# A recommender's attention kernel: the copies of embeddings behind the relu, twin transfers issued by SP, the last weighing on Pool and DVE, and a hint at the loops' jump

## The chip, the cores and the metric

The kernel runs on one core of a Trainium2 chip. Its engines are the tensor engine (PE, with its weight loads shown apart as PEld), VectorE (DVE), ScalarE (ACT), GpSimd (POOL) and SyncE (SP), which only issues transfers. The metric is the device time in microseconds of one execution, as the median of some runs. All data is fp32.

## The reference

For 16384 examples, 26 embedding rows of 64 numbers each are gathered from tables. Three attention layers with two heads run over the 26 fields of every example, a small dense network runs beside them, and one logit per example comes out:

```python
def _interacting_layer(att, wq, wk, wv, wres):
    q, k, v = (split_heads(einsum('bfe,eo->bfo', att, w)) for w in (wq, wk, wv))
    attn = softmax(einsum('hbik,hbjk->hbij', q, k), axis=-1)
    out = merge_heads(einsum('hbij,hbjd->hbid', attn, v)) + einsum('bfe,eo->bfo', att, wres)
    return relu(out)

logit = relu(X @ lin_W + lin_b)
emb = emb_tables[arange(26), sparse_idx]          # (16384, 26, 64)
att = emb
for l in range(3): att = _interacting_layer(att, Wq[l], Wk[l], Wv[l], Wres[l])
h = relu(concat([X[:, 26:], emb_flat]) @ dnn_W1 + dnn_b1)
h = relu(h @ dnn_W2 + dnn_b2)                     # 256, then 128 wide
y = sigmoid(logit + concat([att_flat, h]) @ out_W)
```

The part `att_flat @ out_W` is the "weighing" that the change moves: each of the 26 x 64 attention outputs of an example times its own weight, and all of that summed.

## The kernel before

An iteration handles 256 examples as 128 pairs; there are 64 iterations. The two examples of a pair lie in partitions 0 to 63 and 64 to 127, one embedding element to a partition. A unit of work is one layer for a chunk of 16 pairs, so that an iteration has 24 units: 8 chunks for each of 3 layers. The pairs' columns of a unit are 16 x 26 = 416.

**Slots.** Every engine but POOL runs through the same list of slots, 24 to an iteration (`over_slots`, L172). The body of the loop holds slots 10 to 33; slot 24 to 33 is slot 0 to 9 of the next iteration. In slot s, PE makes queries and keys for unit s+7 (L315, L318), values for unit s+1 (L333), the residual and the attention output of unit s (L345, L368), and the scores of unit s+5 (L382). DVE follows the scores with the row maximum and subtraction (L567, L569), and in the same slot turns the exponentials of unit s+4 into transposed probabilities (L576 to L586). ACT makes the exponentials (L455), copies queries and keys and values out of PSUM (L462, L468), and ends a unit with the relu that writes `x` (L537). PE cannot start the next slot's L315 before that relu, since a layer reads what the layer before wrote 8 units ago; and it cannot write new scores before DVE's subtraction of the ones before.

**Embeddings.** POOL gathers the rows of an iteration two ahead: 52 indirect transfers in 7 groups, the first six of 8 and the last of 4 (L288), behind an addition that makes the indices (L279). It starts when SP has loaded the indices, which SP issues in slot 10 (L238), behind the two sets of four transfers of that slot (L220, L232) and behind the transfers of slot 9 (L250, L254), whose first waits for DVE's sigmoid. In slots 10 to 16, at the end of each, PE transposes one group (L396), and ACT copies it twice, to `by_field` (L481) and to `x0` (L482). In ACT's program the two copies stand ahead of the slot's relu. After the copies of slot 14, and in slot 17, ACT also issues four transfers each that bring `by_field` into the form that the dense network wants, the "twins" (L494, L502). The dense network's matmuls (L416) lie in slots 17 to 30.

**The weighing.** In slot 24 PE runs 26 matmuls over the finished `x` (L355), ACT copies their result in slot 32 (L527), and PE adds it to the logit there (L438).

**Order.** Each engine's program is written by hand as slots, with semaphores between engines. Transfers issued by one engine go out in its program's order. SP's program in an even slot is: wait for the queries and keys, issue four transfers of `k_bd` (L220), wait for the transposed probabilities, issue four of `pt_bd` (L232).

Of the kernel before, what the change touches and what calls it, by code (L numbers as in the profile page):

```python
# [7 lines left out]
HEADS, LAYERS, HIDDEN1, HIDDEN2 = 2, 3, 256, 128  # L8
# [22 lines left out]
EARLY_TWINS = 8  # L31
PRODUCTS = 2 * (TWINS + 1)
DNN_SLOT, PER_SLOT = 17, 2
H1_SLOT, L2_SLOT, H2_SLOT = 7, 8, 9
ATT_SLOT, FINAL_SLOT, SIGMOID_SLOT = 0, 8, 9
# [6 lines left out]
def interacting_attention_recommender(nc, table, idx, offs, xt, wq, wk, wv, wr, w1, b1, w2, b2,  # L42
# [8 lines left out]
    with ctx:  # L51
        def sb(name, shape, dt=fp32):
            return ctx.enter_context(nc.sbuf_tensor(name, shape, dt))
# [17 lines left out]
        ow_att_in = sb("ow_att_in", [PE_ROWS, FIELDS])  # L71
        ow_att_sb = sb("ow_att_sb", [PE_ROWS, FIELDS, FP])
# [49 lines left out]
        ow_att_ready = sem("ow_att_ready")  # L122
# [21 lines left out]
        att_done, att_ready = sem("att_done"), sem("att_ready")  # L144
# [10 lines left out]
        cleared, sp_cleared, act_cleared, pe_cleared = (sem(n) for n in ("cleared", "sp_cleared", "act_cleared", "pe_cleared"))  # L155
# [33 lines left out]
        def _(sp):  # L189
# [5 lines left out]
            sp.wait_ge(w_zeroed, 3)  # L195
            for e, half in enumerate(halves):
                sp.dma_start(w1_emb[half, :, :], w1[DENSE:, :].rearrange("(i t f) o -> t f i o", t=2, f=EMB)[e]).then_inc(dnn_w_loaded, 16)
                sp.dma_start(ow_att_in[half, :], ow_att).then_inc(ow_att_loaded, 16)
# [11 lines left out]
            def slot(it, s):  # L210
# [22 lines left out]

                i, there = turn(it, s, TURN, ahead=2)
# [28 lines left out]
        def _(pool):  # L263
            pool.memset(ow_att_sb[:, :, :], 0.0).then_inc(w_zeroed, 1)
# [8 lines left out]
            def gather(it, first):  # L273
# [19 lines left out]
            gather(0, True)  # L293
            with pool.Fori(1, ITERATIONS) as it:
                gather(it, False)

        @block.tensor
        def _(pe):
# [3 lines left out]
            def slot(it, s):  # L302
# [44 lines left out]

                i, there = turn(it, s, ATT_SLOT, ahead=-1)  # L350
                if there:
                    wait(pe, x_ready, (i + 1) * UNITS)
                    pe.wait_ge(ow_att_ready, 2)
                    for f in range(FIELDS):
                        last = pe.matmul(t_ps[quads[f % 4], 0, 0:PAIRS], ow_att_sb[:, f, :],  # L355
                                         x[:, :, :, f].rearrange("p c n -> p (c n)"),
                                         start=f < 4, stop=f >= FIELDS - 4, skip_group_check=True)
                    last.then_inc(att_done, 1)
# [74 lines left out]
                if there:  # L433
                    wait(pe, att_ready, i + 1)
# [13 lines left out]
        def _(act):  # L448
            act.wait_ge(buf_zeroed, 7)

            def slot(it, s):
# [18 lines left out]


# [12 lines left out]


                i, there = turn(it, s, EMBED_SLOT + EARLY_TWINS // 2, ahead=1)
                if there:
                    wait(act, x0_ready, i * GROUPS + EARLY_TWINS // 2)
                    act.sem_inc(act_cleared, 1)
                    wait(act, dnn_done, i)  # L490
                    act.sem_inc(act_cleared, 1)
                    for e, half in enumerate(halves):
                        for t in range(2):
                            act.dma_start(x_dnn[halves[t], 0:EARLY_TWINS, e, :],  # L494
                                          by_field[half, t:2 * EARLY_TWINS:2, :]).then_inc(early_loaded, 16)
                i, there = turn(it, s, EMBED_SLOT + GROUPS, ahead=1)
                if there:
                    wait(act, x0_ready, (i + 1) * GROUPS)
                    act.sem_inc(act_cleared, 1)
                    for e, half in enumerate(halves):  # L500
                        for t in range(2):
                            act.dma_start(x_dnn[halves[t], EARLY_TWINS:, e, :],  # L502
                                          by_field[half, 2 * EARLY_TWINS + t::2, :]).then_inc(late_loaded, 16)

                i, there = turn(it, s, H1_SLOT)
                if there:
                    wait(act, dnn_done, i + 1)
                    act.wait_ge(dnn_w_loaded, DNN_LOADS)
                    for half in range(2):
                        last = act.activation(h1[:, half, :, :].rearrange("p e n -> p (e n)"),  # L510
                                              d_ps[:, 0, half * EXAMPLES:(half + 1) * EXAMPLES],
                                              ACT.Relu, bias=b1_sb[:, half:half + 1])
                    last.then_inc(h1_ready, 1)
                    if isinstance(i, int) and i == 0:
                        act.wait_ge(w_zeroed, 3)
                        act.wait_ge(ow_att_loaded, 32)
                        for e, half in enumerate(halves):
                            act.activation(ow_att_sb[half, :, e:e + 1], ow_att_in[half, :].unsqueeze(2), ACT.Copy).then_inc(ow_att_ready, 1)
                i, there = turn(it, s, H2_SLOT)
                if there:  # L520
                    wait(act, l2_done, i + 1)
                    act.activation(h2[:, :, :].rearrange("p e n -> p (e n)"), d_ps[:, 0, 0:EXAMPLES], ACT.Relu,
                                   bias=b2_sb[:, 0:1]).then_inc(h2_ready, 1)
                i, there = turn(it, s, FINAL_SLOT, ahead=-1)
                if there:
                    wait(act, att_done, i + 1)
                    act.activation(att_sb[:, :], t_ps[:, 0, 0:PAIRS], ACT.Copy).then_inc(att_ready, 1)  # L527
                i, there = turn(it, s, SIGMOID_SLOT, ahead=-1)
                if there:
                    wait(act, final_done, i + 1)  # L530
                    act.activation(lin[:, :], t_ps[0:2, 0, 2 * PAIRS:3 * PAIRS], ACT.Relu, bias=lb_sb[:, 0:1]).then_inc(lin_ready, 1)

                i, u, n, there = unit(it, s)
                if there:
                    l, c = divmod(u, CHUNKS)
                    wait(act, o_done, n + 1)
                    act.activation(x[:, c, :, 0:FIELDS], o_ps[:, 0, 0:COLS].rearrange("p (n f) -> p n f", f=FIELDS), ACT.Relu).then_inc(x_ready, 1)  # L537
# [9 lines left out]
        def _(dve):  # L547
# [9 lines left out]
            dve.tensor_reduce(pick[:, :], ident[:, :].rearrange("p (q r) -> p r q", r=FP)[:, 0:2, :], AX, ALU.add).then_inc(pick_ready, 1)  # L557

            dve.sem_inc(logit_ready, 1)
            wide = [PE_ROWS, TILES, FIELDS]  # L560
# [74 lines left out]
```

## Time and profile before

| | before |
|---|---|
| median of 3 runs | 9071.03 us (9065.57 to 9110.9) |
| the profiled execution | 9070.68 us |
| its span | 9068.9 us |
| PE busy | 7694.8 us (85%) |
| DVE busy | 5070.8 us (56%) |
| ACT busy | 4197.5 us (46%) |
| POOL busy | 3205.2 us (35%) |
| granted PE clock, mean | 0.944 |

The span runs from the first instruction's start to the last one's end. Busy shares are taken over the whole span; what an engine waits for is told by the waits, and only the waits of the engine that sets the pace cost time. Slots of the loop's body are found in the timeline by PE's L315, which begins each of them.

### The profile page before, as it was taken

The page shows a single profiled execution, that of the slowest core. Times are in us where ns is not written, and L with a number is a line of the kernel's source. Part 1 is how long each engine was busy: PE and PEld are TensorE (multiplying, and loading weights), DVE is VectorE, ACT ScalarE, POOL GpSimd, SP SyncE. Part 2 cuts the span into 40 slices and gives each one's busy share as a digit, 9 for nine tenths or more (in the row PEclk, how much of TensorE's full clock was granted, in tenths as well). Part 3 has the DMA queues.
Part 4 walks back from the last instruction along what each step waited for, and adds up shares of the span by engine and source line. Part 5 has one row for each costly group of instructions (what it writes and reads, how often), then busy time and mean ns, then how long its engine had stood idle before and what let it go on. Part 6 is the DMA issues. An engine that isn't in the chain of part 4 may idle for free.

```text
span 9068.9 us, 407058 instructions
## 1 busy us (share of the span) xinstructions
PE 7694.8 (85%) x175360; PEld 4974.0 (55%) x175360; DVE 5070.8 (56%) x9416; ACT 4197.5 (46%) x7427; POOL 3205.2 (35%) x3401
## 2 busy tenths in 40 slices
PE   5888888888888888888888888888888888888888
PEld 3555555555555555555555555555555555555555
DVE  4555555555555555555555555555555555555555
ACT  3444444444444444444444444444444444444444
POOL 6243342433423324334243242332433424334230
PEclk9999999999999999999999999999999999999999
DMA  4444444444445445445454444444444444444454
GB/s 99 103 113 106 110 114 103 112 106 109 113 100 115 108 105 116 104 107 113 103 114 112 105 113 101 112 110 106 113 106 112 111 105 113 106 109 112 102 115 91
DMA packets 741693, 981.23 MB, mean 108 GB/s; under 512 B 173610, under 2 KB 588599, under 8 KB 740151
## 3 DMA queue, kind: packets, MB, share of 16 engines
q1 hardware_dynamic: 412470, 737.70, 34.6%
q0 software_dynamic: 106496, 109.26, 5.9%
q10 hardware_dynamic: 221184, 109.08, 5.8%
q8 instruction: 1532, 25.10, 1.2%
q14 instruction: 11, 0.08, 0.0%
HBM read 116.47 MB, written 0.07 MB: 13 GB/s over the span
## 4 chain that ended last, share of the span: by engine, by line
PE 75%; issue 7%; ACT 6%; DMA 4%; ACTq 4%; SPq 3%; POOL 1%; DVE 0%; POOLq 0%; DVEq 0%
PE qk_ps L315 14%; PE o_ps L368 13%; PE s_ps L382 12%; PE o_ps L345 11%; PE d_ps L416 8%; PE v_ps L333 8%; PE t_ps L355 3%; DMA k_bd<-qk_sb 3%; ACTq L494 3%; PE t_ps L396 3%; SPq L220 3%; ACT x L537 2%; ACT by_field L481 2%; ACT x L482 1%; ACT qk_sb L462 1%
## 5 line engine op out<-in xcount | busy, mean ns | idle before, releaser
L288 POOL DMA_INDIRECT rows<-in_table,idx_now x3328 | 3182.6, 956 | 1057.6 <-issue 990.4
L567 DVE TENSOR_REDUCE row_max<-s_ps 128x16 f32<-128x416 f32 x1536 | 908.7, 592 | 3686.3 <-PE s_ps L382 3629.9
L315 PE MATMUL qk_ps<-x,w_k 64*64 64x416 f32 x6144 | 1522.1, 571 | 1224.9 <-ACT x L537 938.7
L368 PEld LDWEIGHTS o_ps<-pt_bd,v_sb 128*32 128x32 f32 x49152 | 1138.5, 112 | 1124.5 <-issue 878.7
L462 ACT ACTIVATE qk_sb<-qk_ps 128x832 f32<-128x832 f32 x1536 | 1324.4, 862 | 683.0 <-PE qk_ps L318 625.6
L279 POOL TENSOR_TENSOR idx_now<-idx_in,offs_sb 128x52 int32<-128x52 int32 x64 | 21.1, 330 | 4540.6 <-DMA idx_in<-in_idx 4537.8
L455 ACT ACTIVATE e_sb<-e_sb 128x416 f32<-128x416 f32 x1536 | 848.1, 552 | 1513.9 <-DVE e_sb L569 1500.9
L318 PE MATMUL qk_ps<-x,w_q 64*64 64x416 f32 x6144 | 1529.7, 575 | 0.0
L368 PE MATMUL o_ps<-pt_bd,v_sb 128*32 128x104 f32 x49152 | 1501.3, 261 | 21.7 <-DMA pt_bd<-pt_sb 9.7
L333 PEld LDWEIGHTS v_ps<-w_v,x 64*64 64x64 f32 x49152 | 1150.8, 146 | 637.8 <-issue 631.4
L345 PE MATMUL o_ps<-x,w_r 64*64 64x416 f32 x6144 | 1488.8, 562 | 1.4 <-ACT x L537 1.0
L382 PE MATMUL s_ps<-k_bd,qk_sb 128*32 128x104 f32 x49152 | 1421.5, 254 | 55.9 <-DMA k_bd<-qk_sb 53.1
L537 ACT ACTIVATE x<-o_ps 128x416 f32<-128x416 f32 x1536 | 803.1, 523 | 1228.2 <-PE o_ps L368 820.3
L382 PEld LDWEIGHTS s_ps<-k_bd,qk_sb 128*32 128x32 f32 x49152 | 1178.2, 110 | 99.2 <-DMA k_bd<-qk_sb 83.9
L315 PEld LDWEIGHTS qk_ps<-x,w_k 64*64 64x64 f32 x6144 | 323.9, 135 | 1655.9 <-issue 1655.9
L586 DVE STREAM_TRANSPOSE pt_sb<-p_sb 128x512 f32<-128x512 f32 x1536 | 1093.0, 712 | 93.2
L333 PE MATMUL v_ps<-w_v,x 64*64 64x64 f32 x49152 | 1109.2, 231 | 0.6 <-issue 0.6
L416 PE MATMUL d_ps<-x_dnn,w_emb 128*128 128x256 f32 x3328 | 960.6, 408 | 0.0
L581 DVE TENSOR_TENSOR p_sb<-e_sb,row_inv 128x416 f32<-128x416 f32 x1536 | 912.3, 594 | 58.6
L569 DVE TENSOR_TENSOR e_sb<-s_ps,row_max 128x416 f32<-128x416 f32 x1536 | 908.3, 591 | 52.3
L468 ACT ACTIVATE v_sb<-v_ps 128x512 f32<-128x512 f32 x1536 | 911.2, 593 | 14.9 <-PE v_ps L333 10.3
L576 DVE TENSOR_REDUCE row_sum<-e_sb 128x16 f32<-128x416 f32 x1536 | 883.5, 575 | 0.0
(44 smaller groups left out, 3683.3 us busy)
## 6 DMA issues: line engine op xcount, KB each, us to landing
pt_bd<-pt_sb SPq DMA_DIRECT2D x3072, 128.0 KB
k_bd<-qk_sb SPq DMA_DIRECT2D x3072, 104.0 KB
x_dnn<-by_field ACTq DMA_DIRECT2D x256, 256.0 KB
rows<-in_table,idx_now POOLq DMA_INDIRECT x3328
x_dnn<-by_field ACTq DMA_DIRECT2D x256, 160.0 KB
x_all<-in_xt SPq DMA_DIRECT2D x64, 39.0 KB
idx_in<-in_idx SPq DMA_DIRECT2D x65, 26.0 KB, 3.1
w_emb<-in_w SPq DMA_DIRECT2D x2, 832.0 KB
```

Source lines behind the costliest of these rows:

```text
L288: pool.indirect_dma_start(out=rows[:, f, half], out_offset=None, in_=table, in_offset=bass.IndirectOffsetOnAxis(ap=idx_now[:, 2 * f + e:2 ...
L315: pe.matmul(qk_ps[halves[1 - e], 1, 0:COLS], w_k[half, l, :], src[half, c, :, 0:FIELDS], start=True, stop=True)
L318: last = pe.matmul(qk_ps[half, 0, 0:COLS], w_q[half, l, :], src[half, c, :, 0:FIELDS], start=True, stop=True)
L333: last = pe.matmul(v_ps[halves[r], e, g * EMB:(g + 1) * EMB], src[half, c, 4 * g + 2 * r:4 * g + 2 * r + 2, :], w_v[half, l, :], start=Tru ...
L345: pe.matmul(o_ps[half, 0, 0:COLS], w_r[half, l, :], src[half, c, :, 0:FIELDS], start=True, stop=False, skip_group_check=True)
L368: last = pe.matmul(o_ps[quads[b], 0, g * QCOLS:(g + 1) * QCOLS], v_sb[u % VSLOTS][:, e, g, HD * h:HD * h + HD], pt_bd[u // 2 % 2][:, :, u ...
L382: last = pe.matmul(s_ps[quads[a], 0, g * QCOLS:(g + 1) * QCOLS], queries, k_bd[u // 2 % 2][:, :, u % 2, p * FIELDS:(p + 1) * FIELDS], star ...
L416: last = pe.matmul(into, w1_emb[:, t, hidden], x_dnn[:, t, :, :].rearrange("p e n -> p (e n)"), start=t == 0, stop=False)
L462: act.activation(qk_sb[:, u % QSLOTS, :, :], qk_ps[:, :, 0:COLS], ACT.Copy).then_inc(qk_ready, 1)
L537: act.activation(x[:, c, :, 0:FIELDS], o_ps[:, 0, 0:COLS].rearrange("p (n f) -> p n f", f=FIELDS), ACT.Relu).then_inc(x_ready, 1)
L581: dve.tensor_tensor(p_sb[:, :, 0:FIELDS], e[:, :, :], row_inv[:, :].unsqueeze(2).to_broadcast(wide), ALU.mult).then_inc(p_ready, 1)
L586: dve.transpose(pt_sb[u // 2 % 2][:, u % 2, :, :], p_sb[:, :, :]).then_inc(pt_done, 1)
```

## The change

Five things are changed.

1. In ACT's slot the order is now: exponentials, queries and keys, values, the dense network's and the sigmoid's steps, the relu, and behind it the two copies of embeddings.
2. The twins are issued by SP in slots 15 and 17, no longer by ACT in slots 14 and 17.
3. PE's 26 matmuls of slot 24 and ACT's copy are gone. POOL multiplies each of the last layer's 8 chunks of `x` by the weights into one of two buffers (`weigh`), between the groups of its gathers: chunk 0 ahead of group 4, chunks 1 and 2 ahead of group 5, chunk 3 ahead of group 6, and chunks 4 to 7 behind them. DVE sums chunk c over the fields in slot 20+c, behind that slot's transpose.
4. New waits come with it: POOL waits for the chunk's relu and for DVE's sum of two chunks before, DVE for POOL's product, and ACT's relu of the first layer for the product that reads the `x` it overwrites.
5. The loops of PE, ACT, DVE and SP carry a hint at their jump back.

```diff
-            with eng.Fori(0, ITERATIONS - 1) as it:
+            with nc.Fori(0, ITERATIONS - 1, engines=bass.OrderedEngineSet([eng.engine]), hint_back_edge=True) as it:
...
+WEIGH_BEFORE = {4: (0,), 5: (1, 2), 6: (3,)}
...
+            def weigh(it, c):
+                wait(pool, x_ready, it * UNITS + ((LAYERS - 1) * CHUNKS + c + 1))
+                pool.wait_ge(ow_att_loaded, 32)
+                wait(pool, att_done, it * CHUNKS + (c + 1))
+                pool.sem_inc(cleared, 1)
+                pool.tensor_tensor(weighed[c % 2][:, :, :], x[:, c, :, 0:FIELDS],
+                                   ow_att_sb[:, :].unsqueeze(1).to_broadcast([PE_ROWS, CHUNK, FIELDS]),
+                                   ALU.mult).then_inc(weighed_done, 1)
+                pool.wait_ge(weighed_done, it * CHUNKS + (c + 1))
+                pool.sem_inc(cleared, 1)
...
                 for g in range(GROUPS):
+                    if weighing:
+                        for c in WEIGH_BEFORE.get(g, ()):
+                            weigh(it - 2, c)
...
-            with pool.Fori(1, ITERATIONS) as it:
-                gather(it, False)
+            gather(1, False, False)
+            with pool.Fori(2, ITERATIONS) as it:
+                gather(it, False, True)
+                for c in range(4, CHUNKS):
+                    weigh(it - 2, c)
+            for it in range(ITERATIONS - 2, ITERATIONS):
+                for c in range(CHUNKS):
+                    weigh(it, c)
...
 (DVE, behind the slot's transpose; WEIGH = 4)
+                i, u, n, there = unit(it, s - WEIGH)
+                if there and u >= (LAYERS - 1) * CHUNKS:
+                    c = u % CHUNKS
+                    wait(dve, weighed_done, i * CHUNKS + (c + 1))
+                    if c == 0:
+                        wait(dve, final_done, i)
+                    dve.tensor_reduce(att_sb[:, c * CHUNK:(c + 1) * CHUNK], weighed[c % 2][:, :, :], AX, ALU.add).then_inc(att_done, 1)
...
 (ACT, the relu, now ahead of the copies)
+                    if l == 0 and not (isinstance(i, int) and i == 0):
+                        wait(act, weighed_done, (i - 1) * CHUNKS + (c + 1))
+                    act.activation(x[:, c, :, 0:FIELDS], o_ps[:, 0, 0:COLS].rearrange("p (n f) -> p n f", f=FIELDS), ACT.Relu).then_inc(x_ready, 1)
```

POOL's program in the body of its loop, from the gathers of group 4 (rows of 8) to the jump, before:

```order
L288 DMA rows<-in_table,idx_now 128x64 [waits xt_done]
L288 DMA rows<-in_table,idx_now 128x64 x7
L284 REGISTER_ALU
L288 DMA rows<-in_table,idx_now 128x64 [waits xt_done]
L288 DMA rows<-in_table,idx_now 128x64 x7
L284 REGISTER_ALU
L288 DMA rows<-in_table,idx_now 128x64 [waits xt_done]
L288 DMA rows<-in_table,idx_now 128x64 x3
L294 REGISTER_ALU
L294 COMPARE_AND_BRANCH
```

The same place now, from the end of group 3 to the product of chunk 2:

```order
L300 TENSOR_TENSOR weighed<-x,ow_att_sb 128x416 [waits att_done]
L321 REGISTER_ALU [waits weighed_done]
L325 DMA rows<-in_table,idx_now 128x64 [waits xt_done]
L325 DMA rows<-in_table,idx_now 128x64 x7
L172 REGISTER_ALU
L172 REGISTER_ALU [waits ow_att_loaded,x_ready]
L300 TENSOR_TENSOR weighed<-x,ow_att_sb 128x416 [waits att_done]
L172 REGISTER_ALU [waits weighed_done]
L172 REGISTER_ALU [waits ow_att_loaded,x_ready]
L300 TENSOR_TENSOR weighed<-x,ow_att_sb 128x416 [waits att_done]
```

Products now stand between the groups of gathers, each with waits of its own, where only gathers stood.

DVE's program of slots 20 and 21, from the transpose of slot 20 on, before (`e_sb` is the exponentials, `s_ps` the scores):

```order
L586 STREAM_TRANSPOSE pt_sb0<-p_sb 128x512 [waits pt_landed0]
L170 REGISTER_ALU
L567 TENSOR_REDUCE row_max<-s_ps 128x16 [waits s_done]
L569 TENSOR_TENSOR e_sb0<-s_ps,row_max 128x416 [waits max_done]
L576 TENSOR_REDUCE row_sum<-e_sb1 128x16 [waits exp_done]
```

And now:

```order
L592 STREAM_TRANSPOSE pt_sb0<-p_sb 128x512 [waits pt_landed0]
L172 ISA
L601 TENSOR_REDUCE att_sb<-weighed0 128x16 [waits final_done,weighed_done]
L172 REGISTER_ALU
L573 TENSOR_REDUCE row_max<-s_ps 128x16 [waits s_done]
L575 TENSOR_TENSOR e_sb0<-s_ps,row_max 128x416 [waits max_done]
L582 TENSOR_REDUCE row_sum<-e_sb1 128x16 [waits exp_done]
```

The sum L601, with its wait for POOL, stands ahead of the next slot's maximum and subtraction.

ACT's program of slot 13, before:

```order
L468 ACTIVATE v_sb<-v_ps 128x512 [waits o_done,v_done]
L170 REGISTER_ALU
L481 ACTIVATE by_field<-t_ps 128x512 [waits xt_done]
L482 ACTIVATE x<-t_ps 128x128x4
L537 ACTIVATE x<-o_ps 128x16x26 [waits o_done]
```

And now:

```order
L493 ACTIVATE qk_sb<-qk_ps 128x832 [waits k_landed0]
L499 ACTIVATE v_sb<-v_ps 128x512 [waits o_done,v_done]
L528 ACTIVATE x<-o_ps 128x16x26 [waits o_done]
L172 REGISTER_ALU
L540 ACTIVATE by_field<-t_ps 128x512 [waits xt_done]
L541 ACTIVATE x<-t_ps 128x128x4
```

The relu (L537, now L528) has moved ahead of the two copies, and so ahead of their wait for PE's transposes.

## Rows read from the trace of the kernel before

**Rows 1.** The waits of PE: who was waited for, us in total, times, longest.

```profile
PE qk_ps L315 <- ACT x L537: 938.7, 379, 7.1
PE qk_ps L315 <- issue: 216.3, 63, 3.8
PE qk_ps L315 <- ACT x L482: 66.4, 64, 1.7
PE s_ps L382 <- DMA k_bd<-qk_sb: 53.1, 60, 3.1
```

**Rows 2.** Timeline of slots 11 to 14: start us, us, what, [idle before <- releaser].

```profile
4108.01 0.57 PE L315 MATMUL qk_ps<-x,w_k 64*64 64x416 f32 x2 [1.91 <-ACT x L537]
...
4112.29 0.60 ACT L481 ACTIVATE by_field<-t_ps 128x512 f32<-128x512 f32 x1 [1.94 <-PE t_ps L396]
...
4113.26 0.53 ACT L537 ACTIVATE x<-o_ps 128x416 f32<-128x416 f32 x1
...
4114.03 0.57 PE L315 MATMUL qk_ps<-x,w_k 64*64 64x416 f32 x2 [1.77 <-ACT x L537]
...
4120.05 0.66 PE L315 MATMUL qk_ps<-x,w_k 64*64 64x416 f32 x2 [1.77 <-ACT x L537]
...
4127.67 0.57 PE L315 MATMUL qk_ps<-x,w_k 64*64 64x416 f32 x2 [1.77 <-ACT x L537]
```

**Rows 3.** Groups by line, PE: busy us, mean ns | idle before.

```profile
L355 PE MATMUL t_ps<-x,ow_att_sb 128*32 128x128 f32 x3328 | 304.6, 527 | 0.6 <-ACT x L537 0.6
```

**Rows 4.** Stretches: us, busy of PE, PEld, DVE, ACT, POOL, PEclk, DMA share, GB/s.

```profile
4056.30:4084.10 27.80, 27.54 (x640) 17.73 (x640) 18.94 (x36) 14.21 (x24) 0.00 (x0) 1.00 0.40 87
4120.10:4123.60 3.50, 3.50 (x45) 1.61 (x45) 0.99 (x2) 1.54 (x3) 2.89 (x3) 0.54 0.78 202
```

**Rows 5.** Timeline of slot 33 to the first gather.

```profile
4096.03 0.92 PE L382 MATMUL s_ps<-k_bd,qk_sb 128*32 128x104 f32 x32
...
4101.27 0.94 DVE L596 RECIPROCAL result<-denom 2x128 f32<-2x128 f32 x1
...
4102.47 0.27 SPq L250 DMA_DIRECT2D out<-result  x1
...
4104.06 3.27 SPq L220 DMA_DIRECT2D k_bd<-qk_sb  x4
...
4110.40 0.36 SPq L238 DMA_DIRECT2D idx_in<-in_idx  x1
...
4113.75 0.30 POOL L279 TENSOR_TENSOR idx_now<-idx_in,offs_sb 128x52 int32<-128x52 int32 x1 [78.57 <-DMA idx_in<-in_idx]
...
4115.03 0.96 POOL L288 DMA_INDIRECT rows<-in_table,idx_now  x1 [0.98 <-POOL idx_now L279]
```

**Rows 6.** Groups by line, POOL.

```profile
L288 POOL DMA_INDIRECT rows<-in_table,idx_now x3328 | 3182.6, 956 | 1057.6 <-issue 990.4 <-POOL idx_now L279 57.8 <-PE t_ps L396 9.5
L279 POOL TENSOR_TENSOR idx_now<-idx_in,offs_sb 128x52 int32<-128x52 int32 x64 | 21.1, 330 | 4540.6 <-DMA idx_in<-in_idx 4537.8 <-DMA rows<-in_table,idx_now 1.7 <-DMA offs_sb<-in_offs 1.1
L264 POOL MEMSET ow_att_sb<- 128x832 f32 x1 | 0.8, 792 | 0.3 <-POOLq L625 0.3
L267 POOL MEMSET ident<- 128x128 f32 x1 | 0.2, 220 | 0.0
```

**Rows 7.** Groups by line, DVE.

```profile
L569 DVE TENSOR_TENSOR e_sb<-s_ps,row_max 128x416 f32<-128x416 f32 x1536 | 908.3, 591 | 52.3
L576 DVE TENSOR_REDUCE row_sum<-e_sb 128x16 f32<-128x416 f32 x1536 | 883.5, 575 | 0.0
```

**Rows 8.** Timeline of slot 26 (PE), and SP's L250 at both ends.

```profile
298.01 0.28 SPq L250 DMA_DIRECT2D out<-result  x1
...
4059.54 0.57 PE L315 MATMUL qk_ps<-x,w_k 64*64 64x416 f32 x2
...
4062.30 0.90 PE L382 MATMUL s_ps<-k_bd,qk_sb 128*32 128x104 f32 x32
...
9005.96 0.27 SPq L250 DMA_DIRECT2D out<-result  x1
```

More of the change, by code:

```diff
@@ L271, in _, with gather @@
             pool.wait_ge(offs_loaded, 16)
-            def gather(it, first):
+            def weigh(it, c):
[8 more added lines that the diff above has]
+                pool.sem_inc(cleared, 1)
+            def gather(it, first, weighing):
                 wait(pool, idx_loaded, (it + 1) * 16)
@@ L346, in slot @@
                                   start=True, stop=False, skip_group_check=True)
[L350 to L358, printed above, removed]
                 i, u, n, there = unit(it, s)
@@ L433, in slot @@
                 if there:
-                    wait(pe, att_ready, i + 1)
+                    wait(pe, att_done, (i + 1) * CHUNKS + 2)
                     wait(pe, h2_ready, i + 1)
@@ L469, in slot @@
                                    v_ps[:, :, 0:QUADS * EMB], ACT.Copy).then_inc(v_ready, 1)
+                i, there = turn(it, s, H1_SLOT)
+                if there:
+                    wait(act, dnn_done, i + 1)
+                    act.wait_ge(dnn_w_loaded, DNN_LOADS)
+                    for half in range(2):
+                        last = act.activation(h1[:, half, :, :].rearrange("p e n -> p (e n)"),
+                                              d_ps[:, 0, half * EXAMPLES:(half + 1) * EXAMPLES],
+                                              ACT.Relu, bias=b1_sb[:, half:half + 1])
+                    last.then_inc(h1_ready, 1)
+                i, there = turn(it, s, H2_SLOT)
+                if there:
+                    wait(act, l2_done, i + 1)
+                    act.activation(h2[:, :, :].rearrange("p e n -> p (e n)"), d_ps[:, 0, 0:EXAMPLES], ACT.Relu,
+                                   bias=b2_sb[:, 0:1]).then_inc(h2_ready, 1)
+                i, there = turn(it, s, SIGMOID_SLOT, ahead=-1)
+                if there:
+                    wait(act, final_done, i + 1)
+                    act.activation(lin[:, :], t_ps[0:2, 0, 2 * PAIRS:3 * PAIRS], ACT.Relu, bias=lb_sb[:, 0:1]).then_inc(lin_ready, 1)
+                i, u, n, there = unit(it, s)
+                if there:
+                    l, c = divmod(u, CHUNKS)
+                    wait(act, o_done, n + 1)
+                    if l == 0 and not (isinstance(i, int) and i == 0):
+                        wait(act, weighed_done, (i - 1) * CHUNKS + (c + 1))
+                    act.activation(x[:, c, :, 0:FIELDS], o_ps[:, 0, 0:COLS].rearrange("p (n f) -> p n f", f=FIELDS), ACT.Relu).then_inc(x_ready, 1)
                 for g in range(GROUPS):
@@ L483, in slot @@
                                        t_ps[:, 0, 0:wide].rearrange("p (f n) -> p n f", n=PAIRS), ACT.Copy).then_inc(x0_ready, 1)
[L486 to L537, printed above, removed]
```

40 lines of the change are left out of this document (29 added, 11 removed).

## The prediction

> **What bounds the kernel now.** I read the waits of PE first. Its largest wait by far is the one ahead of L315 for ACT's relu L537: 938.7 us in 379 waits; 216.3 us follow in 63 waits "issue", one for each jump of the loop, then 66.4 for the copies L482 and 53.1 for the transfers of `k_bd` [rows 1]. Everything PE waits for in the loop is a matter of how a slot is ordered. Next the timeline: in slot 11 PE starts at 4108.01 and slot 12 at 4114.03, 6.02 us later, of which the last 1.77 are idle; ACT had started the first copy only at 4112.29, behind PE's transposes, and so the relu at 4113.26 [rows 2]. Where there is no such wait a slot is PE's own work: from 4056.3 to 4084.1 PE is busy 27.54 of 27.80 us in six slots of about 4.65, at granted clock 1.00 (the level of 2.4 GHz) [rows 4]. So the slots with embeddings are bound by ACT's order and the others by PE.
>
> The body takes, by SP's L250 (once an iteration), (9005.96 - 298.01) / 62 = 140.45 us [rows 8]. What surrounds the 62 intervals is the prologue, the first loop and the last slots.
>
> I then looked for what is slack now and hangs on new waits. POOL's gathers begin late in the body: in this iteration the sigmoid's last step starts at 4101.27, SP issues L250 at 4102.47, `k_bd` at 4104.06, the indices at 4110.40; they land and are added at 4113.75, and the first gather starts at 4115.03 [rows 5]. That is 12.56, say 12.6 us, behind L250, and nothing in it waits for the jump of PE: DVE had its last scores of slot 33 before PE's jump (matmuls from 4096.03) [rows 5]. POOL waited 4537.8 us for indices [rows 6], about 73 us an iteration in which it had nothing to do.
>
> **The change part by part.**
>
> Relu ahead of the copies, and twins on SP: both take the 938.7 us of [rows 1] away, 14.9 us for each of 63 iterations. In an embedding slot the relu can start when its attention output is done, before the transposes; what is left is PE's 6.02 - 1.77 = 4.25 us. What could be late next is `k_bd`, issued by the same SP that now also issues eight twins. Before, 53.1 us were lost to it; at worst twins cost as much again in each of two slots, some 2 us an iteration. They fall in slots 15 and 17, and below I show that these slots are covered.
>
> Matmuls L355: 3328 in 304.6 us [rows 3], 4.8 us an iteration off PE.
>
> Hint at the jump: at most 216.3 / 63 = 3.4 us an iteration. The first gather, measured above from L250, doesn't move by it.
>
> If nothing new were late, an iteration would be 140.45 - 14.9 - 4.8 - 3.4 = 117.3 us.
>
> The new wait. POOL now does in order: 32 gathers (groups 0 to 3), product 0, 8 gathers, products 1 and 2, 8 gathers, product 3, 4 gathers, product 4. DVE's sum of chunk c stands in slot 20+c, and behind it on DVE stand the maximum and subtraction of slot 21+c, without which PE can't write the scores L382 of slot 22+c. So a late product stops PE, not only the sum. The sums' own place: slot 20 starts some 45 us behind L250 if PE runs unhindered (seven slots of 4.25 and three of 4.65, 1 us for the last copies, one slot that waits some 3 us for `k_bd`, begun 5 us ahead of L250). The transpose of a slot ends about 7 us behind its start, so sum 4 of slot 24 is wanted at 45 + 18.6 + 7 = 70.6.
>
> When product 4 is there, from L250:
> - 12.6 us to the first gather [rows 5].
> - 52 gathers. One takes (3182.6 + 990.4) / 3328 = 1.254 us with its gap [rows 6]; to the end of the last that is 64.9 us.
> - Products 0 to 3 between them. The trace has no fp32 product on POOL. From below: the addition of 52 numbers takes 0.30 us [rows 5, 6], and 416 numbers can't be faster. From above: eight times that, 2.4 us, as if it had no fixed part. With a memset's fixed part of 0.12 us (0.220 for 128, 0.792 for 832 numbers [rows 6]) the addition's rest gives 1.5 us for 416; with twice a memset's 0.81 ns a number on top of the addition it is 0.9. I take 1.2, between these two. Around a product come waits: 0.98 us from L279 to the gather behind it [rows 5] in place of 0.30, and 0.4 ahead, my guess from the usual gap of 0.30. One alone costs 2.3 us, the second of a pair 1.8. Sum: 3 x 2.3 + 1.8 = 8.7 us.
> - Product 4 itself: 1.6 us.
>
> Together 87.8 us, 17 us after it is wanted. This is what covers slots 10 to 20: whatever PE, ACT and SP win or lose there, up to some 14 us, changes nothing.
>
> From product 4 on: sum 0.58 us (as L576), maximum 0.59 and subtraction 0.59 [rows 7], with their gaps and semaphores 2.0 us; then PE's scores of slot 26. From these (4062.30) to the next L250 (4102.47) before took 40.17 us [rows 5, 8]; I take 40.0, as slots 26 to 33 are PE's own work already and lose none of the parts removed. The hint gives nothing here, since L250 hangs on slot 33's scores. Last, PE idles three times, in slots 23, 25 and 26, for about 6, 5 and 3 us. Behind idling the clock falls: from 4120.1 to 4123.6 it was 0.54, near the level of 1.2 GHz [rows 4], and that slot took 7.62 instead of 6.02 us [rows 2]. One such loss of 1.6 us falls behind the last stop, on the path.
>
> An iteration: 12.6 + 64.9 + 8.7 + 1.6 + 2.0 + 40.0 + 1.6 = 131.4 us, 9.05 less than before. It holds for 62 iterations (products stand among the gathers of iterations 2 to 63): 561 us. The one without gathers gets the full 140.45 - 117.3 = 23, and the last slots lose their L355, 5 us. Sum 589 us. Against the execution's own 9070.68 us (1.8 above its span, and 0.4 below the median) that gives 8482; I say 8480 us.
>
> What a product costs by the Trainium skill (GPSIMD Engine Reference, section 3.1) is 4497 ns for a `tensor_tensor` of 2048 fp32 numbers, an estimate of about 1.0 us for 416. By it the sum would be 5 x 0.2 x 62 = 62 us lower, 8420. No row here shows it; it lies inside my range.
>
> On another cost row and rule can be set side by side: L279 took 330 ns in the mean [rows 6] where the one beside the matmuls of slot 11 took 0.30 us [rows 5], so something now and then holds it. The skill (SBUF — State Buffer, "two separate sides") says that DVE's operation with two SBUF inputs and a POOL operation that reads SBUF exclude each other for a whole instruction. By it a product could wait for one DVE operation of 0.59 us, at most 5 x 0.59 x 62 = 183 us in all. For products 1, 3 and 4 DVE stands waiting, so that I count none.
>
> **The rivals.**
>
> A, nothing new is late: POOL's products don't hold DVE, and an iteration takes 117.3 us. For it: POOL is busy only 35% and 73 us of an iteration it waits. Against: these 73 us lie ahead of the first gather, not behind. Time: 9070.7 - 63 x 23.1 - 5 = 7610 us.
>
> B, the chain holds, but costs more: the product at 2.4 us and 0.5 us more for each return to gathers. For it: nothing bounds the waits between two kinds of POOL work but one row. 5 x 1.2 + 3 x 0.5 = 7.5 us more, 138.9 an iteration, 8950 us. The other end, a product of 0.3 us and no loss of clock: 125.3 an iteration, 8105 us.
>
> C, slower than before: the granted clock stays low after the stops. PE idles three times, some 14 us between slots 22 and 26, and slots 26 to 33 are pure PE work on the path. At the lower level a slot of 4.65 us takes up to twice that. It decides when the low stretch behind slot 26 costs more than 1.6 + 9.05 = 10.7 us, which is about two and a half slots at double length (21 us of low clock). If it lasted four slots, 17 us above the 1.6 would be lost: 148.4 an iteration and 9540 us. Against it: the low stretch of [rows 4] is 3.5 us long and goes by itself. For it: an iteration before has no three stops in a row of this length.
>
> D, the hint has no effect, or the twins on SP delay a transfer behind slot 20. In the forecast both are at nothing, the first since it lies off the path.
>
> **How the numbers follow.** Two executions of this kernel can't be told apart under about 0.5%, 45 us. The chain with POOL as its limit, with costs between the ends of B: 85 in 100 (of that 3 above 8800 and 3 below 8200). A: 8. C: 5. Something else of a few us an iteration: 2. The likeliest is 8480. For 8 in 10 the range is 8200 to 8800; A and C lie outside. In the price of product and waits that is about 4.5 us an iteration down and 5.2 up. Faster by over 0.5%: 0.92; within: 0.02; slower: 0.06.
>
> **What would show it.** Right, if DVE has a large wait for POOL's product, some 20 us an iteration ahead of the sums; if PE's waits ahead of L382 are for DVE's subtraction and no longer 938.7 us for the relu; if products last 0.9 to 1.5 us; and if L250 comes each 131 us with the first gather still 12.6 behind it. The waits "issue" at the jump should fall from 3.4 us to well under 1, with slot 11 then waiting for `k_bd` instead. Wrong, if the first gather starts earlier, if POOL's products end before slot 24, or if L250 to L250 is near 117 us.

## The result, and the profile after

The changed kernel takes 8363.28 us (median, 8356.02 to 8367.92), against 9081.63 us for the kernel before in the same comparison: a ratio of 0.9205, 95% interval 0.9178 to 0.9232. The forecast was 8480 us within 8200 to 8800. The profiled execution took 8359.15 us, its span 8357.3 us, at a mean granted clock of 0.969.

The waits of PE after (who was waited for, us in total, times, longest), to set beside [rows 1]:

```profile
PE s_ps L413 <- DMA k_bd<-qk_sb: 398.0, 283, 4.2
PE s_ps L413 <- DVE e_sb L575: 206.3, 119, 3.7
PE qk_ps L358 <- issue: 192.2, 63, 3.8
PE o_ps L399 <- DMA pt_bd<-pt_sb: 66.8, 109, 2.2
PE qk_ps L358 <- ACT x L541: 60.5, 63, 1.4
...
PE qk_ps L358 <- ACT x L528: 42.2, 148, 0.4
```

The wait for the relu fell from 938.7 us to 42.2. In its place stand two that were small or not there: for the transfers of `k_bd`, 398.0 us against 53.1, and for DVE's subtraction, 206.3. The larger of the two is the one that the forecast had counted as covered. The second has its cause in DVE's own waits after:

```profile
DVE row_max L573 <- PE s_ps L413: 2029.9, 1233, 58.5
DVE att_sb L601 <- POOL weighed L300: 614.2, 180, 6.8
```

DVE waits 614.2 us for POOL's products. POOL's groups of instructions after (busy us, mean ns | idle before), beside [rows 6]:

```profile
L325 POOL DMA_INDIRECT rows<-in_table,idx_now x3328 | 3199.8, 961 | 1201.2 <-issue 945.4 <-POOL weighed L300 180.2 <-POOL idx_now L312 62.8
L300 POOL TENSOR_TENSOR weighed<-x,ow_att_sb 128x416 f32<-128x416 f32 x512 | 562.1, 1098 | 404.7 <-ACT x L528 160.2 <-DVE att_sb L601 152.3 <-POOL weighed L300 88.0
```

A product takes 1.10 us. The chain that ended last, in shares of the span, says where the pace is set now (in the kernel before it was 75% PE and 1% POOL):

```profile
POOL 33%; PE 30%; issue 16%; SPq 8%; DMA 6%; DVE 4%; ACT 2%; POOLq 1%; ACTq 0%; DVEq 0%
```

One iteration of that chain, from the timeline of the changed kernel: SP's issue of the result, the next indices, the first gather, products 0 to 4 on POOL, the sums of chunks 3 and 4 on DVE, and the next issue of the result.

```profile
4036.15 0.28 SPq L273 DMA_DIRECT2D out<-result  x1
...
4037.81 2.61 SPq L223 DMA_DIRECT2D k_bd<-qk_sb  x4
...
4044.23 0.37 SPq L261 DMA_DIRECT2D idx_in<-in_idx  x1
...
4047.50 0.98 POOL L325 DMA_INDIRECT rows<-in_table,idx_now  x1 [1.00 <-POOL idx_now L312]
...
4087.25 1.11 POOL L300 TENSOR_TENSOR weighed<-x,ow_att_sb 128x416 f32<-128x416 f32 x1
4089.33 0.98 POOL L325 DMA_INDIRECT rows<-in_table,idx_now  x1 [0.97 <-POOL weighed L300]
...
4099.08 1.10 POOL L300 TENSOR_TENSOR weighed<-x,ow_att_sb 128x416 f32<-128x416 f32 x1
4100.67 1.09 POOL L300 TENSOR_TENSOR weighed<-x,ow_att_sb 128x416 f32<-128x416 f32 x1 [0.48 <-POOL weighed L300]
...
4112.49 1.10 POOL L300 TENSOR_TENSOR weighed<-x,ow_att_sb 128x416 f32<-128x416 f32 x1
...
4113.62 0.58 DVE L601 TENSOR_REDUCE att_sb<-weighed 128x16 f32<-128x416 f32 x1 [5.43 <-POOL weighed L300]
4119.29 1.11 POOL L300 TENSOR_TENSOR weighed<-x,ow_att_sb 128x416 f32<-128x416 f32 x1
4120.44 0.59 DVE L601 TENSOR_REDUCE att_sb<-weighed 128x16 f32<-128x416 f32 x1 [2.86 <-POOL weighed L300]
...
4163.98 0.28 SPq L273 DMA_DIRECT2D out<-result  x1
```

DVE stands 5.43 and 2.86 us ahead of two sums, and each time goes on 0.03 to 0.04 us after POOL's product ends. The same three legs, as means over the 61 loops that have both (each from the starts and ends in the timeline), for the kernels compared below. They come from the profiled execution, which need not be the median one: it lies 40 us above the median for the copies ahead of the relu again, 29 for the relu first alone, 37 for the late sums without hint, and within 20 us of it for the others.

| kernel | result issued to first gather | first gather to end of product 4 | end of product 4 to next result | sum, an iteration |
|---|---|---|---|---|
| forecast | 12.6 | 75.2 | 43.6 | 131.4 |
| the change | 11.83 | 73.92 | 43.59 | 129.33 |
| copies ahead of the relu again | 12.01 | 75.99 | 43.80 | 131.80 |
| indices issued first | 5.34 | 75.77 | 43.83 | 124.93 |
| no hint | 12.76 | 73.97 | 43.52 | 130.25 |
| late sums, four buffers | 11.69 | 73.98 | 37.15 | 122.83 |
| late sums, four buffers, indices first | 5.44 | 75.85 | 43.02 | 124.30 |

Before, an iteration took 140.44 us and the first leg 12.25. The last loop of the change, in which POOL gathers nothing, takes 119.6 us.

### The profile page after: what moved, and what is told of

It reads as the page before. It is cut to its first block, busy times and chain, and to the rows that moved or that the text cites. A ratio compares the mean times of both kernels' runs of the same rounds, so it can differ in the third digit from the quotient of the medians.

```text
span 8357.3 us, 405325 instructions
## 1 busy us (share of the span) xinstructions
PE 7288.9 (87%) x172032; PEld 4696.4 (56%) x172032; DVE 5368.2 (64%) x9928; ACT 4139.3 (50%) x7361; POOL 3782.1 (45%) x3912
## 4 chain that ended last, share of the span: by engine, by line
POOL 33%; PE 30%; issue 16%; SPq 8%; DMA 6%; DVE 4%; ACT 2%; POOLq 1%; ACTq 0%; DVEq 0%
POOL rows L325 29%; PE s_ps L413 6%; SPq L223 5%; PE qk_ps L358 5%; DMA k_bd<-qk_sb 5%; PE o_ps L399 5%; PE o_ps L388 4%; POOL weighed L300 4%; PE d_ps L447 4%; PE v_ps L376 3%; SPq L235 2%; ACT qk_sb L493 1%; DVE e_sb L575 1%; DVE row_max L573 1%; PE d_ps L460 1%
## 5 line engine op out<-in xcount | busy, mean ns | idle before, releaser
L413 PE MATMUL s_ps<-k_bd,qk_sb 128*32 128x104 f32 x49152 | 1447.5, 257 | 614.6 <-DMA k_bd<-qk_sb 398.0
L358 PE MATMUL qk_ps<-x,w_k 64*64 64x416 f32 x6144 | 1467.1, 554 | 295.0 <-issue 192.2
L399 PEld LDWEIGHTS o_ps<-pt_bd,v_sb 128*32 128x32 f32 x49152 | 1085.4, 110 | 1125.6 <-issue 1058.8
L399 PE MATMUL o_ps<-pt_bd,v_sb 128*32 128x104 f32 x49152 | 1439.1, 257 | 86.8 <-DMA pt_bd<-pt_sb 66.8
L361 PE MATMUL qk_ps<-x,w_q 64*64 64x416 f32 x6144 | 1477.6, 555 | 0.0
L376 PEld LDWEIGHTS v_ps<-w_v,x 64*64 64x64 f32 x49152 | 1067.4, 139 | 617.1 <-issue 610.6
L388 PE MATMUL o_ps<-x,w_r 64*64 64x416 f32 x6144 | 1371.6, 521 | 1.0 <-ACT x L528 0.7
L528 ACT ACTIVATE x<-o_ps 128x416 f32<-128x416 f32 x1536 | 800.9, 521 | 690.8 <-PE o_ps L399 653.8
L376 PE MATMUL v_ps<-w_v,x 64*64 64x64 f32 x49152 | 1038.1, 222 | 0.0
L447 PE MATMUL d_ps<-x_dnn,w_emb 128*128 128x256 f32 x3328 | 1024.0, 430 | 0.0
L587 DVE TENSOR_TENSOR p_sb<-e_sb,row_inv 128x416 f32<-128x416 f32 x1536 | 975.0, 635 | 58.6
L575 DVE TENSOR_TENSOR e_sb<-s_ps,row_max 128x416 f32<-128x416 f32 x1536 | 908.0, 591 | 52.4
L300 POOL TENSOR_TENSOR weighed<-x,ow_att_sb 128x416 f32<-128x416 f32 x512 | 562.1, 1098 | 404.7 <-ACT x L528 160.2
```

The costliest lines, as they stand in the source:

```text
L358: pe.matmul(qk_ps[halves[1 - e], 1, 0:COLS], w_k[half, l, :], src[half, c, :, 0:FIELDS], start=True, stop=True)
L361: last = pe.matmul(qk_ps[half, 0, 0:COLS], w_q[half, l, :], src[half, c, :, 0:FIELDS], start=True, stop=True)
L376: last = pe.matmul(v_ps[halves[r], e, g * EMB:(g + 1) * EMB], src[half, c, 4 * g + 2 * r:4 * g + 2 * r + 2, :], w_v[half, l, :], start=Tru ...
L388: pe.matmul(o_ps[half, 0, 0:COLS], w_r[half, l, :], src[half, c, :, 0:FIELDS], start=True, stop=False, skip_group_check=True)
L399: last = pe.matmul(o_ps[quads[b], 0, g * QCOLS:(g + 1) * QCOLS], v_sb[u % VSLOTS][:, e, g, HD * h:HD * h + HD], pt_bd[u // 2 % 2][:, :, u ...
L413: last = pe.matmul(s_ps[quads[a], 0, g * QCOLS:(g + 1) * QCOLS], queries, k_bd[u // 2 % 2][:, :, u % 2, p * FIELDS:(p + 1) * FIELDS], star ...
```

## The experiments

All medians stand beside the kernel before of the same comparison. Ratios are to it, with their 95% interval; for the change it is 0.9205 (0.9178 to 0.9232).

| kernel | median us | ratio | interval |
|---|---|---|---|
| late sums, four buffers | 7952.78 | 0.8753 | 0.8722 to 0.8784 |
| the same, late twins in slot 19 | 8011.97 | 0.8804 | 0.8774 to 0.8833 |
| the same as the first, no hint | 8023.83 | 0.8843 | 0.8820 to 0.8866 |
| the same as the first, indices first | 8043.77 | 0.8869 | 0.8850 to 0.8888 |
| the change, indices first | 8089.64 | 0.8922 | 0.8904 to 0.8941 |
| before, relu first and twins on SP | 8229.02 | 0.9053 | 0.9025 to 0.9082 |
| the change | 8363.28 | 0.9205 | 0.9178 to 0.9232 |
| the change without hint | 8419.32 | 0.9288 | 0.9269 to 0.9306 |
| before, relu first alone | 8457.60 | 0.9298 | 0.9262 to 0.9333 |
| the change, copies first again | 8477.28 | 0.9326 | 0.9296 to 0.9357 |
| the change, products made twice | 8714.58 | 0.9575 | 0.9545 to 0.9605 |

**Later sums and more buffers.** The sums go from slots 20 to 27 to slots 24 to 31, and POOL may run four products ahead.

```diff
-WEIGH, FINAL_SLOT, SIGMOID_SLOT = 4, 8, 9
+WEIGH, FINAL_SLOT, SIGMOID_SLOT = 8, 8, 9
-        weighed = [sb(f"weighed{i}", [PE_ROWS, CHUNK, FIELDS]) for i in range(2)]
+        weighed = [sb(f"weighed{i}", [PE_ROWS, CHUNK, FIELDS]) for i in range(4)]
```

(`c % 2` becomes `c % 4`, and the two counts of free buffers 4.)

> The changed kernel with DVE's sum of chunk c in slot 24+c instead of 20+c and four buffers for POOL's products instead of two; nothing else. Theory 1 (POOL's chain sets the pace: first gather, 52 gathers, products 0 to 4 between them, DVE's sum of chunk 3 or 4, then PE): the sums are wanted 18 us later than the products come, DVE's 614 us of waiting for products go to under 50, and an iteration takes what the one loop without gathers took, 119.6 us against 129.3: 62 x 9.7 = 600 us less, about 7760 us. Theory 2 (the pace is PE's with its waits for k_bd, 398 us, and the products only fill gaps): within 0.5% of the changed kernel, 8320 to 8400 us.

It took 7952.78 us, 4.9% less than the change. The waits of DVE and of PE in this kernel:

```profile
DVE att_sb L601 <- POOL weighed L300: 7.0, 4, 2.9
```

```profile
PE s_ps L413 <- DMA k_bd<-qk_sb: 317.0, 260, 4.2
PE qk_ps L358 <- issue: 189.4, 62, 3.5
PE o_ps L399 <- DMA pt_bd<-pt_sb: 82.2, 111, 3.1
```

DVE's 614.2 us of waiting are 7.0, PE's wait for DVE's subtraction is no longer among its large ones, and POOL still needs 73.98 us from its first gather to product 4. So the products' lateness, not their work, cost the change 6.5 us an iteration: theory 1. Its size was too large by 3.2 us an iteration, 122.83 instead of 119.6. The loop that I had taken as the free pace has no gathers, and it waits less for `k_bd`: in this kernel PE waits 2.0 us for it there, and 5.2 us in the loop before. Why it waits less there no run separates. Sums and buffers were changed together; what either gives alone is not tested either. In the other loops SP and `k_bd` bind next. The chain of this kernel:

```profile
PE 58%; SPq 18%; DMA 11%; issue 5%; ACT 4%; DVE 4%; POOL 0%; ACTq 0%; DVEq 0%; POOLq 0%
```

POOL has left it; SP's issuing and the transfers make up 29%. Slots 15 to 17 of one iteration show how:

```profile
3991.05 4.23 SPq L246 DMA_DIRECT2D x_dnn<-by_field  x4
3995.56 3.47 SPq L223 DMA_DIRECT2D k_bd<-qk_sb  x4
3999.21 3.23 SPq L235 DMA_DIRECT2D pt_bd<-pt_sb  x4
...
4003.09 0.92 PE L413 MATMUL s_ps<-k_bd,qk_sb 128*32 128x104 f32 x32 [2.09 <-DMA k_bd<-qk_sb]
```

SP issues without a pause from 3991 to 4002, the last `k_bd` is out at 3999.0 and is used from 4003.09, and PE has stood 2.09 us for it.

**The copies ahead of the relu again, in the changed kernel.** The block with L540 and L541 moves from behind the relu L528 to its old place, ahead of the dense network's and the sigmoid's steps and the relu; nothing else.

> The changed kernel with ACT's two copies of embeddings ahead of the relu again, twins still on SP. Theory 1 (POOL's chain, which covers slots 10 to 20 by about the 9.7 us between 129.3 and the 119.6 of the loop without gathers): seven slots get their 1.77 us of idle PE back, 12.4 us, of which 9.7 are covered; 2.7 us an iteration, with a lowered clock up to 5, come through: 8530 to 8680 us. Theory 2 (the relu's place is worth what PE waited for it before, in full): 12.4 us and more an iteration, 9140 us or above.

It took 8477.28 us, 1.3% more than the change. That is 1.8 us an iteration by the medians, and 2.5 (131.80 us) in the profiled execution. PE waits again for ACT's relu (here L541), 689.5 us:

```profile
PE qk_ps L358 <- ACT x L541: 689.5, 441, 2.2
...
PE s_ps L413 <- DMA k_bd<-qk_sb: 108.5, 129, 3.5
```

Of some 10 us an iteration of renewed waiting (689.5 us against 42.2) 1.8 to 2.5 reach the time. The rest was covered: DVE's wait for products fell from 614.2 us to 121.7, and PE's for `k_bd` from 398.0 to 108.5. Theory 1 holds, with the time 50 us under its range.

**The relu first, alone, in the kernel before.** The two copies and the twins, still on ACT, go behind the relu.

> The kernel before with one part of the change alone: ACT's relu ahead of the two copies and the twins; the twins are still issued by ACT, the weighing is still PE's, no hint. Theory 1 (part by part the relu's place removes nearly all of PE's 938.7 us of waiting, and without POOL's products nothing covers it): 14.9 us an iteration less 1 to 3 us for the twins on ACT in slot 14, so 127 to 128.5 us an iteration and 8220 to 8320 us, no slower than the whole change. Theory 2 (the whole change is needed, as copies behind the relu delay exponentials and keys): above 8600 us.

It took 8457.60 us, above theory 1's range and below theory 2's. In the waits of PE the relu's share is small (here L504, 74.9 us, up to 4.5 us at a time), but the transfers have taken a part of its place:

```profile
PE s_ps L382 <- DMA k_bd<-qk_sb: 306.2, 235, 5.7
...
PE o_ps L368 <- DMA pt_bd<-pt_sb: 161.9, 132, 4.4
PE qk_ps L315 <- ACT x L504: 74.9, 40, 4.5
```

One step of program order on ACT thus gives 7.0% of the 8.0% that the whole change gives. I had put the waits that follow at 1 to 3 us an iteration; they took about 5.7 in the profiled execution (131.21 us measured, against 140.44 - 14.9 = 125.5).

**Relu first and twins on SP, in the kernel before.** The weighing stays on PE, and there is no hint.

> The kernel before with ACT's relu ahead of the copies and the twins on SP in slots 15 and 17; weighing on PE, no hint. Theory 1: the 14.9 us an iteration are gone in full, and some of it comes back as waits for k_bd behind the twins, 2 to 4 us: 127.5 to 129.5 us an iteration, 8250 to 8380 us, the same as the whole change, whose weighing on POOL then gave nothing. Theory 2 (the weighing's 4.8 us of PE are gained in the whole change): 0.5 to 4% slower than the whole change, 8400 to 8680 us.

It took 8229.02 us, 0.9053 (0.9025 to 0.9082), under the range of both theories and clearly under the change's 0.9205. An iteration is 127.48 us. So what the rest of the change adds, weighing on POOL and the hint together, makes it slower: 8229 to 8363 us. The change without the hint, further below, tells the two apart: the weighing costs 2.6% (0.9288 against 0.9053), and the hint gives 0.9% back. The move of the twins alone gives 2.6% over the kernel with the relu first (0.9053 against 0.9298). With it PE's wait for `pt_bd` falls from 161.9 us to 60.8 and that for the relu from 74.9 to 3.0; that for `k_bd` stays (306.2 and 315.2). Theory 1 was right in saying that the weighing gained nothing, and still too kind to it. This holds for the sums where the change has them. With late sums and no hint the weighing on POOL takes 0.8843 against the same 0.9053, and is 2.3% faster: taking the 26 matmuls off PE pays once their replacement comes in time.

**The indices issued first, in the changed kernel.** In slot 10 SP issues `idx_in` (L261) ahead of `k_bd` and `pt_bd`.

> The changed kernel with one transfer moved: SP issues the next indices (idx_in) in slot 10 ahead of the four k_bd and four pt_bd transfers instead of behind them; sums and buffers as in the change. In the profile of the change that is 4044.23 - 37.8 = 6.4 us earlier. Theory 1 (POOL's chain sets the pace, the pace without it is 122.8 us an iteration as in the run with late sums): 129.3 - 6.4 = 122.9, at the border of both, 7950 to 8020 us. Theory 2 (the late sums helped since DVE was freed for something else, the moment of the first gather is of no account): 8340 to 8400 us.

It took 8089.64 us, 3.1% less than the change, with one small transfer moved. The first gather came 6.49 us earlier (5.34 against 11.83 behind the result) and an iteration became 4.40 shorter. The two other legs lose 1.85 and 0.24 again: POOL's products now wait longer for the sums that free their buffers, 298.4 us against 152.3 in the change:

```profile
POOL weighed L300 <- DVE att_sb L601: 298.4, 121, 20.8
```

Theory 1's direction is shown; its time was missed by 70 us above its range.

**Late sums and indices first together.**

> Late sums and four buffers together with the indices issued first in slot 10. Theory 1 (once the sums are late POOL has slack and its start is of no account; what is left is SP's issue of k_bd): no gain over 7953 us, and 0.4 to 0.7 us an iteration lost as k_bd of slot 10, for which slot 11 waits, goes out behind one transfer more: 7950 to 8000 us. Theory 2 (both gains add): 6.4 us an iteration, 7560 us.

It took 8043.77 us: slower than the late sums alone, by 1.3% or 1.5 us an iteration. The same edit that gives 3.1% where POOL sets the pace costs 1.3% where it does not, as `k_bd` of slot 10 goes out 0.70 us later (2.37 against 1.67 us behind the result) and PE's wait for `k_bd` is 416.2 us instead of 317.0. That is theory 1 with a price two to four times what I gave. The whole loss lies in slot 11: over the loops' iterations PE waits there 2.2 us for `k_bd` in the mean, where it waited 0.6 with late sums alone. 0.7 us of it are the delay itself. The first gathers now start beside these transfers, 5.44 us behind the result instead of 11.69; whether that lengthens them no run separates.

**No hint, in the changed kernel.**

> The changed kernel without the hint at the loops' jump. Theory 1 (the jump of PE lies beside DVE's sigmoid and SP's transfers, from which the first gather follows, so it is off the path): within 0.5% of the change, 8330 to 8400 us; PE's wait issue goes from 3.05 back to about 3.4 us a jump. Theory 2 (the hint's 0.4 us count): 25 us more, 8388 us, which this can hardly tell from nothing. A hint that worked in full would have cost 3.4 x 62 = 210 us here when taken away: 8570 us; the wait of 3.05 us that is left speaks against it.

It took 8419.32 us, 0.9288 (0.9269 to 0.9306) against 0.9205: the hint is worth about 0.9%, 0.92 us an iteration, and neither theory had it. PE's branch at the jump (shortest, median, longest in ns), first in the change, then without the hint:

```profile
L178 PEldq COMPARE_BRANCH  x63: 88/3138/3813, 278.4 to 8287.2; - x63
```

```profile
L178 PEldq COMPARE_BRANCH  x63: 83/4806/5387, 281.2 to 8349.2; - x63
```

In the kernel before, also without a hint, its median was 3689 ns. So the hint saves 1.7 us of a jump that has become 1.1 us dearer in the changed program; why it became dearer is open. How it reaches the chain is seen at ACT and SP behind the jump, without the hint:

```profile
4066.14 0.28 SPq L273 DMA_DIRECT2D out<-result  x1
4066.68 0.33 SPq L277 DMA_DIRECT2D x_all<-in_xt  x1
```

```profile
4067.17 0.86 ACT L493 ACTIVATE qk_sb<-qk_ps 128x832 f32<-128x832 f32 x1 [1.88 <-PE qk_ps L361]
```

The queries and keys of slot 10 are copied by 4068.0, 1.0 us after SP has issued `x_all`, and SP's `k_bd`, which stands ahead of the indices, waits for them. With the hint the same copy ended before `x_all` was out (4036.05 against 4037.01), and the result's issue was what came last. The first leg is 12.76 us without the hint and 11.83 with it, a difference of 0.93 us, and the whole difference of an iteration is 0.92.

**No hint, with late sums.**

> The kernel with late sums and four buffers (7953 us), without the hint. There POOL covers nothing. Theory 1 (the hint shortens the jump by 0.4 us at most and that lies beside SP's way to the k_bd of slot 10, for which slot 11 waits): within 0.4%, 7930 to 7990 us. Theory 2 (the jump is on the path once POOL is not): 0.4 to 3 us an iteration more, 7980 to 8140 us.

It took 8023.83 us against 7952.78, ratios 0.8843 and 0.8753: the hint is worth 1.0% here too. That is 1.7 us an iteration in the profiled executions, as much as the jump's 1.7, but 1.1 by the medians. Theory 2's direction: what follows the jump is on the path in both kernels.

**Each product made twice, in the changed kernel.** The first goes into a spare tile; it is work that nothing needs.

```diff
+                pool.tensor_tensor(spare[:, :, :], x[:, c, :, 0:FIELDS],
+                                   ow_att_sb[:, :].unsqueeze(1).to_broadcast([PE_ROWS, CHUNK, FIELDS]),
+                                   ALU.mult).then_inc(spare_done, 1)
+                pool.wait_ge(spare_done, it * CHUNKS + (c + 1))
```

> The changed kernel with each product on POOL made twice, first into a spare tile, with a wait for it. The first is work that nothing needs. Theory 1 (products 0 to 4 lie on the chain that sets the pace): five times 1.10 us and a wait of 0.48, as between the products of a pair, 7.9 us an iteration, 8363 + 62 x 7.9 = 8850 us. Theory 2 (the pace is set by gathers and transfers alone, products fit into gaps): under 1% more, below 8450 us.

It took 8714.58 us, 135.02 us an iteration, 5.7 more. The timeline of POOL in this kernel shows what one more product costs:

```profile
4282.48 1.10 POOL L302 TENSOR_TENSOR spare<-x,ow_att_sb 128x416 f32<-128x416 f32 x1
4283.66 1.09 POOL L306 TENSOR_TENSOR weighed<-x,ow_att_sb 128x416 f32<-128x416 f32 x1
```

The second starts 1.18 us behind the first, not 1.10 + 0.48: five times 1.18 are 5.9 us, measured 5.7. The products 0 to 4 lie on the chain nearly one for one; my 7.9 had the wrong gap.

**Late twins in slot 19, with late sums.**

> Late sums and four buffers (7953 us), with SP issuing the late twins in slot 19 instead of 17; they are wanted in slot 21. Theory 1 (with POOL off the path the pace is SP's issue of k_bd, and twins ahead of it in two neighbouring pairs of slots add up): PE's wait of some 2 us in slots 17 and 19 goes in part, 0.5 to 2 us an iteration, 7830 to 7920 us. Theory 2 (the issue time is the same wherever it stands, or the dense network of slot 21 now waits): 7950 to 8050 us.

It took 8011.97 us, 0.8804 (0.8774 to 0.8833) against 0.8753: no gain, theory 2. PE's wait for `k_bd` rose from 317.0 to 376.9 us. The expectation looked in the wrong place: over the loops' iterations PE waits 2.5 us in slot 17, behind the early twins of slot 15 as in the timeline of the late sums, and only 0.4 in slot 19. With the late twins moved these are 2.7 and 0.6. Where on SP the early twins would cost least stays open.

## Why the prediction was right, and which steps of it were not

**The bound.** "A late product stops PE, not only the sum" is what happened: the chain is 33% POOL, the product made twice costs 5.7 us an iteration, the first gather made earlier saves 4.4, and late sums free 6.5. The rival A had 7610 us for the case that nothing new is late. The late sums, which are that case, took 7953 us, so even that rival's price was too low by 5.5 us an iteration (122.83 against 117.3): the 117.3 held nothing for twins and `k_bd`, which I had put at 2 us an iteration at worst and as covered, while PE waits for `k_bd` 317 to 398 us in all, 5 to 6 us an iteration. The 117.3 also took the whole 3.4 us of the jump off, of which 3.05 are still waited for.

**The terms.** The first leg was put at 12.6 us from one iteration; its mean is 11.83. The chain on POOL was put at 75.2 and is 73.92: a product is 1.10 us instead of 1.2. In the timeline above it starts as soon as the gather ahead of it ends (its row at 4087.25, where the last gather started at 4086.29), where I had guessed 0.4 us ahead of each. The return to a gather costs 0.97 us, the very 0.98 of [rows 5]. The Trainium skill's figure (GPSIMD Engine Reference, section 3.1), 4497 ns for 2048 numbers, had given about 1.0 us for the product: the measured 1.098 us lies halfway between that estimate and my 1.2. The third leg was put at 43.6 and is 43.59, but that is luck in one term. I had 1.6 us for a lowered clock behind the last stop. In the iteration shown the granted clock is 0.71 from 4113.0 to 4118.8, between the levels of 1.2 and 2.4 GHz, so that the scores at 4115.48 take 1.61 us for 0.92, and 1.00 (2.4 GHz) from 4118.8 to 4135.5: the slow stretch lies before product 4 ends and not in this leg. What fills the 1.6 us is PE's wait of 1.42 us for `k_bd` in slot 27 (1.3 in the mean), which the forecast did not have. The rows are those of PE's scores around products 3 and 4:

```profile
4115.48 1.61 PE L413 MATMUL s_ps<-k_bd,qk_sb 128*32 128x104 f32 x32 [2.52 <-DVE e_sb L575]
...
4122.29 0.92 PE L413 MATMUL s_ps<-k_bd,qk_sb 128*32 128x104 f32 x32 [0.51 <-DVE e_sb L575]
...
4128.98 0.92 PE L413 MATMUL s_ps<-k_bd,qk_sb 128*32 128x104 f32 x32 [1.42 <-DMA k_bd<-qk_sb]
```

**The cover.** I wrote that product 4 comes 17 us after it is wanted, and that up to some 14 us of slots 10 to 20 would change nothing. It is about 8: product 4 is there 85.8 us behind the result, and slot 24, whose sum wants it some 7 us after its start, starts at 70.9 in the mean. Slot 20 starts at 51.6 us and not at 45; the terms that I gave for the 45 add up to 42.7, and slot 17 alone holds PE for `k_bd` 2.98 us in the iteration shown. So DVE's waits for products are 614.2 / 62 = 9.9 us an iteration, not 20, and PE stands for DVE's subtraction only 206.3 / 62 = 3.3 us, where I had three stops of about 6, 5 and 3. With some 10 us of idle PE put back, 1.8 to 2.5 come through. The time did not suffer from this error, since a chain that covers 8 us sets the pace as well as one that covers 17.

**The hint.** "The first gather doesn't move by it" is the step that failed. SP's indices stand behind `k_bd` of slot 10, and that waits for a copy that follows PE's jump. In the kernel before, the result and this copy came within 0.1 us of each other (`x_all`, issued behind the result, and the copy both ended at 4103.3); I read only the one that came last, and the other takes over as soon as the jump gets dearer. And the jump did not fall "to well under 1": its wait is 192.2 us in all, 3.05 us a jump, with the hint.

**The rivals.** B's dear end and C did not come. The granted clock went up, 0.969 against 0.944. But C was not put to the test: its condition, some 14 us of idle PE between slots 22 and 26, did not come either, only the 3.3 us above. A, that nothing new is late, is refuted by DVE's 614.2 us of waits; the late sums show what it would have been worth.

**POOL and DVE side by side.** I counted nothing for a product that waits for a DVE operation with two SBUF inputs, and in the change none did: all 512 products took 1.087 to 1.118 us. The delay fell on DVE. Its L587 reads both inputs from SBUF and takes 0.59 us alone; the 107 that overlapped a product of POOL took 1.17 us in the mean and up to 2.18, and 105 of them took longer than alone and ended some 0.45 us behind the product:

```profile
4082.85 0.59 DVE L587 TENSOR_TENSOR p_sb<-e_sb,row_inv 128x416 f32<-128x416 f32 x1
...
4087.35 1.47 DVE L587 TENSOR_TENSOR p_sb<-e_sb,row_inv 128x416 f32<-128x416 f32 x1
```

The second stands beside product 0, from 4087.25 to 4088.36. The subtraction L575, which reads the scores from PSUM, took 0.59 us with a product beside it or without. In all DVE lost 62 us so, 1.0 us an iteration; how much of it reached the time no run shows.

**The sum.** 131.4 - 129.33 = 2.07 us an iteration in 62 loops is 128 us, and the prologue and the last loops differ by some 5 the other way: the distance from 8482 to the profiled 8359, 123 us.

## What to carry to other kernels

A chain of small waits around one engine with much idle time can set the pace all the same, if its work begins late in the loop: ask not how idle the engine is but when its first piece of work becomes possible, and when its last is wanted. Here the result was moved more by the place of the consumer (sums 4 slots later, 4.9%) and of one small transfer (3.1%) than by the matmuls that were saved (2.3%, and only with the sums late). When several edits go in together, run them apart: two of the five made a faster kernel than all five.

## What the runs showed of the hardware

- An fp32 product of two SBUF operands with 416 numbers a partition takes 1.087 to 1.118 us on POOL in the change, and up to 1.54 us with late sums and 1.45 made twice, where some fell on a DVE operation with two SBUF inputs; the DVE operation in turn takes 1.17 us in the mean for 0.59 where it overlaps a product in the change. A second product behind the first, with a plain wait, starts 1.18 us after it, and the first indirect transfer behind one starts 0.97 us after its end.
- Issuing a twin costs its engine's sequencer time wherever it stands: for the early twins 951 ns in the median on ACT before (L494) and 671 ns on SP after (L246), for the late ones 656 ns (L502) and 641 ns (L254). It is not free on either.
- A hint at a loop's jump shortened PE's branch from 4.81 to 3.14 us in a body of more than 5000 PE instructions (2688 matmuls and as many weight loads); it did not remove it.
